# A decoder layer on eight cores: score banks opened by 32-row matmuls from bias and mask stored in blocks of 32 partitions

## The edit

A second copy of the bias for the transposed scores, of the bias for the maxima, and of the mask is made in SBUF, in which the 32 partitions of row group p hold what bank p needs, one block of 32 output partitions after the other. The copies are made by 64 SBUF-to-SBUF DMAs (16 for each bias, 32 for the mask), issued by SyncE behind the input loads. A bank for maxima, or for self-attention's transposed scores, is then opened by matmuls of 32 rows and 32 output partitions, 512 columns each: four for a maximum bank, eight for a transposed one of A. A transposed bank of B is opened by four matmuls of 32 rows, 128 output partitions and 128 columns. The first openings (M.L for sequences 0 and 1, T.A for sequence 0) keep the full identity. To make room, several buffers of later stages now lie in the old bias memory, with two waits on ScalarE for the copies; three semaphores of the mask become one.

```diff
--- before.py
+++ after.py
@@ -166,6 +166,12 @@
         distance = sb("distance", [P, 2 * P], F16)
         biasT = sb("biasT", [P, 2, H, P], F16)
         bias_q = sb("bias_q", [P, H, P], BF16)
+        bias_rows = sb("bias_rows", [P, 2, NB, HB * P], F16)
+        bias_q_rows = sb("bias_q_rows", [P, NB, HB * P], BF16)
+        mask_rows = [raw[s, "qk"][:, :, :].rearrange("p k n -> p (k n)").bitcast(BF16)
+                     .rearrange("p (b j s) -> p b j s", b=N // 2, j=NB) for s in "AB"]
+        spare = biasT[:, :, :, :].rearrange("p x h t -> p (x h t)").bitcast(F32)
+        spare_q = bias_q[:, :, :].rearrange("p h t -> p (h t)").bitcast(F16)
 
         mlp = {b: sb(f"mlp{b}", [BATCH_ROWS[b], BATCH_COLS[b]]) for b in (GATE, UP, TAILS, DOWN)}
         wc = [sb("wc0", [P, FULL * D]), sb("wc1", [P, KT * FF])]
@@ -197,7 +203,7 @@
         mv = {"L": [sb(f"mv_L{n}", [P, 2]) for n in range(N)]}
         total = {s: [sb(f"total_{s}{n}", [P, 1]) for n in range(N)] for s in "AC"}
         squares = {s: [sb(f"squares_{s}{n}", [P, 1]) for n in range(N)] for s in "AC"}
-        squared_C = sb("squared_C", [P, D])
+        squared_C = spare[:, 7 * D:8 * D]
         minus_share = sb("minus_share", [P, 1])
         eps_d = sb("eps_d", [P, 1])
         veps = {s: [sb(f"veps_{s}{n}", [P, 1]) for n in range(N)] for s in "LAC"}
@@ -217,15 +223,13 @@
         rsum = {s: sb(f"rsum_{s}", [P, D]) for s in "AB"}
         att = {s: [sb(f"att_{s}{n}", [P, D]) for n in range(2)] for s in "AB"}
         attT = {s: [sb(f"attT_{s}{n}", [P, 2, KT, P], F16) for n in range(2)] for s in "AB"}
-        xqy = sb("xqy", [P, D])
-        xc = sb("xc", [P, D])
-        xq = sb("xq", [P, D])
+        xqy, xc, xq = (spare[:, (4 + n) * D:(5 + n) * D] for n in range(3))
         xamax = sb("xamax", [P, D // BLK + 2])
         xscale = sb("xscale", [P, D // BLK + 2])
         xinv = sb("xinv", [P, D // BLK])
         xscaled = sb("xscaled", [P, D // BLK])
-        xqT = [sb(f"xqT{n}", [P, 2, KT, P], F16) for n in range(2)]
-        th = sb("th", [P, 2, CW])
+        xqT = [spare[:, n * D:(n + 1) * D].bitcast(F16).rearrange("p (x k t) -> p x k t", x=2, k=KT) for n in range(2)]
+        th = spare[:, 2 * D:4 * D].rearrange("p (n w) -> p n w", n=2)
 
         hh = [mlp[b][:, 0:FF] for b in (GATE, UP)]
         hc, hq = (mlp[DOWN][:, n * FF:(n + 1) * FF] for n in range(2))
@@ -233,7 +237,7 @@
         hscale = [sb(f"hscale{n}", [P, FF // BLK]) for n in range(2)]
         hscale_last = sb("hscale_last", [P, FF // BLK])
         hinv = sb("hinv", [P, FF // BLK])
-        hqT = sb("hqT", [P, 2, FT, P], F16)
+        hqT = spare_q[:, 0:2 * FT * P].rearrange("p (x k t) -> p x k t", x=2, k=FT)
 
         def coarse(c):
 
@@ -359,6 +363,24 @@
                          w_down.rearrange("(m p) f -> p m f", p=P)).then_inc(sem(f"mlp_in{DOWN}"), 16)
             sp.dma_start(maskt[:, :, :], mask.rearrange("b p s -> p b s")).then_inc(sem("mask_in"), 16)
             sp.dma_start(ctxt[:, 1:N, :], ctx[1:N].rearrange("b p d -> p b d")).then_inc(sem("ctx_in"), 16)
+
+            def spread_rows(dst, src, name):
+                for p in QUAD:
+                    for j in QUAD:
+                        sp.dma_start(dst(slice(32 * p, 32 * p + 32), j), src(slice(32 * j, 32 * j + 32), p)).then_inc(sem(name), 16)
+
+            sp.wait_ge(sem("bias_act"), len(BIAS_BANK) // 2)
+            sp.wait_ge(sem("bias_dve"), len(BIAS_BANK) // 2)
+            spread_rows(lambda rows, j: bias_rows[rows, :, j, :],
+                        lambda rows, p: biasT[rows, :, HB * p:HB * (p + 1), :].rearrange("s x h t -> s x (h t)"), "bias_rows_in")
+            sp.wait_ge(sem("biasq"), NB)
+            spread_rows(lambda rows, j: bias_q_rows[rows, j, :],
+                        lambda rows, p: bias_q[rows, HB * p:HB * (p + 1), :].rearrange("q h s -> q (h s)"), "bias_q_rows_in")
+            sp.wait_ge(sem("mask_steps"), 4)
+            sp.wait_ge(sem("w0_lo"), 1)
+            sp.wait_ge(sem("w3_lo"), 1)
+            for n in range(2):
+                spread_rows(lambda rows, j: mask_rows[n][rows, :, j, :], lambda rows, p: maskb[rows, n::2, :], "mask_rows_in")
             for b in range(N):
                 sp.wait_ge(sem(f"work{work_of(b, ('E', 'down'))}_free"), work_used(b, ("E", "down")) + 1)
                 sp.dma_start(out[b], outt[:, b % 2, :]).then_inc(sem(f"stored{b % 2}"), 16)
@@ -412,7 +434,7 @@
                     nc.gpsimd.tensor_scalar(nmr[s][b][:, :], mv[s][b][:, 0:1], rstd[s][b][:, 0:1], -1.0, ALU.mult, ALU.mult)\
                         .then_inc(sem(f"{s}_nmr"), 1)
                     return
-                pool.wait_ge(sem("seen"), 1)
+                pool.wait_ge(sem("mask_steps"), 2)
                 nc.gpsimd.tensor_tensor(rseen[b][:, :], rstd["A"][b][:, :], seen[:, b:b + 1], ALU.mult).then_inc(sem("A_rseen"), 1)
                 nc.gpsimd.tensor_scalar(nmr[s][b][:, :], nmean[s][b][:, :], rstd[s][b][:, 0:1], seen[:, b:b + 1], ALU.mult, ALU.mult)\
                     .then_inc(sem(f"{s}_nmr"), 1)
@@ -695,6 +717,8 @@
 
                 if b:
                     act.wait_ge(sem("xq_done"), b)
+                else:
+                    act.wait_ge(sem("bias_rows_in"), 16 * NB * NB)
                 act.wait_ge(sem("C_nmean"), b + 1)
                 nc.scalar.activation(xqy[:, :], x2[:, b, :], ACT.Identity, bias=nmean["C"][b][:, 0:1]).then_inc(sem("C_xn"), 1)
 
@@ -853,6 +877,10 @@
                     act.wait_ge(sem("hq_round"), b)
                 constant_of_square("hq", b, hh[b % 2], hc)
 
+            def bias_q_read():
+
+                act.wait_ge(sem("bias_q_rows_in"), 16 * NB * NB)
+
             def down_read(b):
 
                 act.wait_ge(sem(f"work{work_of(b, ('E', 'down'))}_full"), work_filled(b, ("E", "down")) + 1)
@@ -860,11 +888,15 @@
             def E_hT0(b):
                 if b:
                     down_read(b - 1)
+                else:
+                    bias_q_read()
                 take(b, ("E", "hT0"), hqT[:, 0, 0:4, :])
 
             def E_hT1(b):
                 if b:
                     down_read(b - 1)
+                else:
+                    bias_q_read()
                 take(b, ("E", "hT1"), hqT[:, 0, 4:FT, :])
 
             def axl_once():
@@ -1308,14 +1340,14 @@
                 maskf = maskt[:, :, :].bitcast(F32)
                 dve.wait_ge(sem("mask_in"), 16)
                 dve.wait_ge(sem("w1_lo"), 1)
-                nc.vector.tensor_scalar(maskf, maskt[:, :, :], 0.0, None, ALU.not_equal).then_inc(sem("mask_read"), 1)
-                dve.wait_ge(sem("mask_read"), 1)
-                nc.vector.tensor_reduce(seen[:, :], maskf, AX_X, ALU.max).then_inc(sem("seen"), 1)
-                dve.wait_ge(sem("seen"), 1)
-                nc.vector.tensor_scalar(seenm[:, :], seen[:, :], -MASKED, None, ALU.mult).then_inc(sem("seenm"), 1)
-                dve.wait_ge(sem("seenm"), 1)
+                nc.vector.tensor_scalar(maskf, maskt[:, :, :], 0.0, None, ALU.not_equal).then_inc(sem("mask_steps"), 1)
+                dve.wait_ge(sem("mask_steps"), 1)
+                nc.vector.tensor_reduce(seen[:, :], maskf, AX_X, ALU.max).then_inc(sem("mask_steps"), 1)
+                dve.wait_ge(sem("mask_steps"), 2)
+                nc.vector.tensor_scalar(seenm[:, :], seen[:, :], -MASKED, None, ALU.mult).then_inc(sem("mask_steps"), 1)
+                dve.wait_ge(sem("mask_steps"), 3)
                 nc.vector.scalar_tensor_tensor(maskb, maskf, -1.0, seenm[:, :].unsqueeze(2).to_broadcast([P, N, P]),
-                                               ALU.add, ALU.mult).then_inc(sem("maskb"), 1)
+                                               ALU.add, ALU.mult).then_inc(sem("mask_steps"), 1)
 
             def add_to_residual(b, s, use, dst, residual):
                 n = work_of(b, use)
@@ -1753,14 +1785,26 @@
                 else:
                     pe.wait_ge(sem("probs"), units_before(last_b, last_s, p) + 1)
 
+            def all_landed(name):
+
+                pe.wait_ge(sem(name), 16 * NB * NB * (2 if name == "mask_rows_in" else 1))
+
             def open_maximum(b, s, pair):
 
                 for p in (2 * pair, 2 * pair + 1):
                     score_bank_free("M", s, b, p)
-                    mask_rhs = bias_q[:, HB * p:HB * (p + 1), :] if s == "L" else \
-                        maskb[:, b, :].unsqueeze(1).to_broadcast([P, HB, P])
-                    nc.tensor.matmul(score[p].rearrange("p (h t) -> p h t", h=HB), identb[:, :], mask_rhs,
-                                     start=True, stop=False)
+                if s == "L" and b < 2:
+                    for p in (2 * pair, 2 * pair + 1):
+                        nc.tensor.matmul(score[p], identb[:, :], bias_q[:, HB * p:HB * (p + 1), :], start=True, stop=False)
+                    return
+                all_landed("bias_q_rows_in" if s == "L" else "mask_rows_in")
+                for j in QUAD:
+                    for p in (2 * pair, 2 * pair + 1):
```

(28 more changed lines are left out.)

## The computation

```python
def _L0_attn_ref(x, ...):          # causal self-attention, 16 heads of 16, with a relative-position bias
    att = jnp.einsum('bhtd,bhsd->bhts', q, k) * (1.0 / math.sqrt(D)) + rel_bias
    att = jax.nn.softmax(jnp.where(causal, att, -jnp.inf), axis=-1)
    return jnp.einsum('bhts,bhsd->bhtd', att, v)... @ W_proj + b_proj
def _L0_xattn_ref(Q, K, V, mask, ...):   # cross-attention, the mask says which context tokens are seen
    scores = jnp.einsum('bhqd,bhkd->bhqk', q, k) / scaling
    scores = jnp.where(mask[:, None, :, :] == 0, NEG, scores)
    return (softmax(scores) @ v)... @ Wo.T
def _L0_ffn_ref(x, ...):           # inputs and weights rounded to FP4 in blocks of 16
    h = jax.nn.silu(fp4_linear(x, w_gate)) * fp4_linear(x, w_up)
    return fp4_linear(h, w_down)
x = x + _L0_attn_ref(_layernorm(x), ...)              # x: (64, 128, 256) float32
x = x + _L0_xattn_ref(_layernorm(x), ctx, ctx, mask)  # ctx: (64, 128, 256)
x = x + _L0_ffn_ref(_layernorm(x), ...)               # 704 hidden columns
```

## The kernel as it stood

| what | value |
|---|---|
| time, median of 3 runs | 237.78 us (236.46 to 238.67) |
| span of the profiled execution, slowest core | 235.5 us (its own device time is not listed; cores 232.2 to 235.5 us) |
| PE, TensorE matmul, busy | 214.9 us (91%) |
| DVE, VectorE, busy | 197.8 us (84%) |
| ACT, ScalarE, busy | 162.7 us (69%) |
| POOL, GpSimd, busy | 146.6 us (62%) |
| chain that ended last | PE 76%, DVE 8%, ACT 7%, DMA 3%, issue 3%, SPq 2% |
| mean granted TensorE clock, dies 0 and 1 | 0.994, 0.998 |

### Profiler output for the unedited kernel

How to read it: one execution, slowest core, us unless ns; L and a number is a source line. 1 busy time by engine, 2 the same in 40 slices (tenths; PEclk the granted TensorE clock), 3 DMA queues, 4 the chain that set the end, 5 groups by cost and what they waited for, 6 DMA issues and landing times.

```text
span 235.5 us, 8244 instructions; the slowest of 8 cores (232.2 to 235.5 us)
## 1 busy us (share of the span) xinstructions
PE 214.9 (91%) x3370; PEld 155.4 (66%) x3370; DVE 197.8 (84%) x377; ACT 162.7 (69%) x380; POOL 146.6 (62%) x228
## 2 busy tenths in 40 slices
PE   0448889999999999999999999999999999998994
PEld 0327467677678776666878876777676655767682
DVE  1669999999997797996799967886899997897894
ACT  3659999868999848896569765827388767355240
POOL 7352876689999683569253942493468795483700
PEclk9988999999999999999999999999999999999999
DMA  4799940000000000000000000000000000000001
GB/s 86 166 257 304 293 136 4 1 3 3 3 3 0 3 4 3 3 4 0 3 25 3 4 0 3 26 3 0 25 3 3 3 3 3 0 25 0 22 3 67
DMA packets 8634, 8.82 MB, mean 37 GB/s; under 512 B 979, under 2 KB 7700, under 8 KB 8598
## 3 DMA queue, kind: packets, MB, share of 16 engines
q1 hardware_dynamic: 8598, 8.30, 12.8%
HBM read 7.25 MB, written 1.05 MB: 35 GB/s over the span
## 4 chain that ended last, share of the span: by engine, by line
PE 76%; DVE 8%; ACT 7%; DMA 3%; issue 3%; SPq 2%; ACTq 0%
PE work L1821 13%; PE work L1843 7%; PE work L1714 6%; PE work L1738 6%; PE score L1762 5%; PE score L1801 4%; PE work L1847 4%; PE work L1742 3%; DMA bvc<-bv_a 3%; PE work L1719 3%; PE work L1695 3%; PE score L1780 3%; PE score L1783 3%; PE score L1781 3%; PE work L1867 3%
## 5 line engine op out<-in xcount | busy, mean ns | idle before, releaser
L772 ACT ACTIVATE probs<-score 128x512 f32<-128x512 f32 x64 | 35.0, 611 | 1.8 <-PE score L1801 1.6
L1843 PE MATMUL work<-wgu,xqT 128*128 128x512 f16 (+1 forms) x84 | 20.1, 362 | 0.5 <-DVE hqT L1273 0.5
L1821 PE MATMUL work<-probs,ones_pad 128*32 128x128 f32 x512 | 20.0, 273 | 0.0
L1293 DVE TENSOR_REDUCE negmax_B<-score 128x8 bf16<-128x1024 f32 x16 | 19.1, 1216 | 0.7 <-PE score L1771 0.7
L1293 DVE TENSOR_REDUCE negmax_A<-score 128x8 bf16<-128x1024 f32 x16 | 18.9, 1219 | 0.6 <-PE score L1771 0.5
L725 ACT ACTIVATE hqT<-work 128x256 f16<-128x256 f32 (+1 forms) x16 | 7.8, 492 | 10.9 <-PE work L1853 10.7
L425 POOL TENSOR_TENSOR mlp<-mlp 128x704 f32<-128x704 f32 x7 | 11.7, 1678 | 5.0 <-ACT mlp L706 4.9
L1821 PEld LDWEIGHTS work<-probs,ones_pad 128*32 128x32 f32 x512 | 14.8, 110 | 0.0
L425 POOL TENSOR_TENSOR xqy<-xqy,xc 128x256 f32<-128x256 f32 x7 | 5.1, 729 | 15.2 <-DVE xc L1231 15.2
L765 ACT ACTIVATE th<-work 128x256 f32<-128x256 f32 (+1 forms) x21 | 7.7, 368 | 9.8 <-PE work L1847 9.7
L1300 DVE RECIPROCAL rsum_A<-work 128x256 f32<-128x256 f32 x8 | 14.0, 1746 | 0.2 <-PE work L1821 0.2
(11 more groups left out here) (250 smaller groups left out, 706.1 us busy)
## 6 DMA issues: line engine op xcount, KB each, us to landing
out<-outt SPq DMA_DIRECT2D x8, 128.0 KB, 1.7
ctxt<-ctx SPq DMA_DIRECT2D x1, 896.0 KB, 14.1
xt<-x SPq DMA_DIRECT2D x1, 768.0 KB, 10.1
mlp<-w_down SPq DMA_DIRECT2D x1, 704.0 KB, 9.9
mlp<-w_gate SPq DMA_DIRECT2D x1, 640.0 KB, 9.3
mlp<-w_up SPq DMA_DIRECT2D x1, 640.0 KB, 10.7
raw_qk_A<-wqk_a SPq DMA_DIRECT2D x1, 512.0 KB, 6.6
raw_qk_B<-wqk_b SPq DMA_DIRECT2D x1, 512.0 KB, 10.5
```

The costliest lines, as they stand in the source:

```text
L772: nc.scalar.activation(probs[:, k % SLOTS, :], score[p], ACT.Exp).then_inc(sem("probs"), 1)
L1293: nc.vector.tensor_reduce(negmax[OF[s]][b % 2][:, 2 * pair:2 * pair + 2, 0:HB], two.rearrange("p (b h t) -> p b h t", b=2, h=HB), AX_X, AL ...
L1821: last = nc.tensor.matmul(bank[32 * strip:32 * strip + 32, c0:c0 + P], columns, probs[:, k % SLOTS, h * P:(h + 1) * P], start=(t + e == 0 ...
L1843: nc.tensor.matmul(out2, xqT[b % 2][:, 0, k, :], wgu[:, wx, k, :, c0:c1], start=(k + wx == 0), stop=False)
```

## Timing with the edit

The edit cost 9.4% of the run time.

The changed kernel takes 260.95 us (median of 5 runs, the least 259.16), the kernel before 237.78 us (median of 5 runs). The ratio is 1.094, with a 95% interval of 1.0885 to 1.0999. (Some runs are disturbed, with one die at a lower clock; all ratios here leave them out.)

What follows compares the result with a forecast made beforehand. TensorE was taken as the limit: 16.5 us saved on openings, less 3.5 for array changes and 3.5 waiting for the bias copy, leaves 9.5; about a third becomes waits, some 6 us arrive: 231.8 us, between 226 and 240.

Steps and rivals of the forecast that it cites:

- the term for the copies: At the start: the bias copy, 1 MB behind the input loads, lands near 39 us, so TensorE stands some 3.5 us.
- 32x32 parts of the array overlap: In the openings: a maximum's falls from 0.87 to about 0.4 us, A's 1.75 to 0.8, B's 0.87 to 0.45; 16.5 us less.
- The evidence given for it: In the kernel before, sixteen 32-row products of 128 columns take 0.34 us, called a quarter or so of their time in series.
- The strongest way to the other side: In the openings: column groups in one row group run serially, about 24 us more, ending near 258 us; slower by over 1%: 0.21.
- The switch between full and divided array: On TensorE around the openings: some 35 more changes at an estimated 0.1 us each give back 3.5 us.
- the forecast's prices: On TensorE, whole kernel: openings save 6.5 us for maxima, 6.5 for A, 3.4 for B; changes of array give back 3.5.
- two thirds of what TensorE saves were to arrive at the end: At the kernel's end: VectorE, ScalarE's exponentials and fixed order turn about a third of 9.5 us into waits; some 6 arrive.
- The premise: In the middle of the kernel TensorE is the limit: busy 59.87 of 60 us from 60 to 120 us, VectorE 51.08.

## Looking back

### Why the prediction was wrong

It forecast 231.8 us, between 226 and 240; the kernel takes 260.95.

**The main cause is the issue of 64 small DMAs, one after the other, by SyncE.** On the profiled core each took at least 0.59 us and 0.79 on average, 50.7 us for all, and TensorE stood for the copies for 8.0, 2.6 and 10.5 us. With the copies and their waits left out, and the divided openings kept, the kernel took 236.78 us, as before (ratio 0.9998). With the copies kept and the old openings put back it took 260.57 us. With the same bytes in 16 DMAs of 128 partitions it took 241.13 us. So the loss belongs to the copies, and some 20 of its 24 us to their number. The Trainium skill, in Perfetto Trace Analysis, section What "DMA-bound" means, counts an issuing engine's queue that is solid with DMA slices as a case of its own, since that window is the making of descriptors and not the movement of data. The trace agrees: SyncE's queue is full from 23.5 to 74.4 us while the DMA engines' share is 0.20 from 40 to 60.

**Step that failed: the term for the copies, one stand of TensorE of some 3.5 us, for a bias copy that lands near 39 us.** They cost 24 us (260.95 against 236.78). The forecast priced the first copy by its bytes at the rate of the loads, and the two other copies at nothing in its sum. The landing of the first was nearly right, at 40.4 us; but it cost a wait of 8.0 us on the profiled core, since TensorE was there at 32.4 (4.9 to 8.1 us on the eight cores). The forecast had taken the time of its arrival, 35.3 us, from the one profiled core of the kernel before, and the others came as early as 32.0. The larger part came from the copies behind it: the mask, ready on VectorE at 49.2 us, had to wait for SyncE until 50.6 and then for 32 more issues, so the opening that before began at 54.45 us began at 75.83. The price of an issue could have been read beforehand: in the trace of the kernel before, SyncE issues its input loads one after the other until 24.5 us, at 0.38 to 0.47 us each for the first ones and up to 3.7 us later.

**A term that was left out: the clock behind a wait.** Behind each stand there is a stretch in which TensorE was granted half its clock, 1.2 instead of 2.4 GHz: 0.50 from 44 to 47 us, 0.50 from 55 to 58 (after 1.00 from 52.8 to 54.4), 0.51 from 76 to 82. The same 24 products took 1.43 us in the first and 0.76 at full clock. The lag behind the kernel before grew from 21.4 us at the mask's opening (75.83 against 54.45) to 23.8 at the next transposition of maxima, over such a stretch.

**Right in its mechanism: 32x32 parts of the array overlap, in different row groups and in different column groups.** The forecast was about 0.4 us for the opening of the four banks of a maximum and 0.8 for A's, and 0.44 and 0.68 were measured where all four are opened in one go; the full ones took 0.95 and 1.73. The Trainium skill, in TensorEngine Tiling (Array Packing), section Key Properties, says that tiles operate independently; the trace agrees, with 16 matmuls of 512 columns in 0.44 us, where two full ones take that long. The evidence given for it was misread, though: 16 products of 128 columns in 0.34 us are not a quarter of what they would take in series but about two fifths, as 0.22 us for 512 columns makes 0.88 us for the sixteen. The strongest way to the other side, that column groups would run one after another and the kernel end near 258 us, came close to the measured time by chance: its mechanism did not occur. The switch between full and divided array was priced at 0.1 us, and cost 0.1 to 0.15. But it weighs on every pair of banks that is opened alone, which the forecast priced like the others. There eight divided matmuls of a maximum took 0.34 us and the transposes behind them 0.15 longer, against 0.43 for two full ones, and the sixteen of a pair of A's took 0.55, so 1.1 us for four banks. So TensorE itself saved less than forecast: 7.9 us from 60 to 193 us without the copies, where the forecast's prices give between 10 and 11 us (an estimate, from its prices for the sets of banks opened there, less their share of the switches).

**Step that failed: two thirds of what TensorE saves were to arrive at the end, some 6 us.** Nothing arrived. From 60 to 193 us, without the copies, the openings' time fell from 27.4 to 19.5 us and the stretch stayed at 133 us. The premise was that an engine busy for 59.87 of 60 us is what ends last. But with all openings left out of the kernel before, 35 us of work, it took 238.26 us, and on a core at full clock it kept the pace of before from 45 to 140 us with TensorE busy for only 80.5 of 95 us. The openings filled time in which TensorE would have waited for others: they stand ahead of the products in its fixed order and wait for nothing but a free bank. Without them the chain that ends last runs through VectorE, ScalarE and GpSimd too, each in its own fixed order, and TensorE's share of it falls from 77 to 45% on that core. VectorE's load seems to be a part of it: with the 16 reciprocals of the sums made cheap, some 20 us less work for VectorE, the kernel before took 237.40 us and the divided openings without copies 235.86, a difference of 0.65% where there had been none. That is small, and not the whole. Which steps hold the rest, on ScalarE, GpSimd or VectorE, was not tried and stays open.

### What to carry to other kernels

Count DMAs as well as bytes: here each cost its queue an issue of some 0.6 us, in series, and whatever was issued behind it started later by that much. An engine that is busy for all of a stretch need not set its pace, if part of its work can be done at any time: that part fills holes, and taking it away uncovers them. The cheapest test is to leave that work out altogether and time what is left, before making it faster; here it would have shown that even openings at no cost gain nothing in this order of steps.

### What the hardware showed that was not expected

- Issuing an SBUF-to-SBUF copy took a median of 0.59 to 0.60 us for 32 KB over 32 partitions and 0.61 to 0.66 us for 128 KB over 128 partitions: four times the bytes cost nearly no more issue time. For 64 KB and 256 KB, issued right behind the loads, it was 0.60 and 1.09 us. The first input loads' issues took 0.38 to 0.47 us in the kernel before.
- 32x32 matmuls of 512 columns, issued for four column groups of two row groups and then of the two others, took 27 ns each in a set of 16 (0.44 us, with the switch behind it) and 21 ns each in a set of 32 (0.68 us). A full one costs 0.22 us, so about eight ran at a time in the first and about ten in the second (estimates from these times). A pair of banks alone took 0.34 us for 8 and 0.55 us for 16.
- With 14.4 us of TensorE's work missing from 95, the busy times of VectorE, ScalarE and GpSimd changed by less than 1.2 us and the pace by 0.2 us.
